# Folding the attention matrix into the output projection of layer 0, and a new order with a deeper ring in layer 1 of a two-layer graph kernel

### What is the reference?

```python
# layer 0, attention (8 heads of 32), feature map elu + 1
q, k = feature_map(x @ wq + bq), feature_map(x @ wk + bk);  v = x @ wv + bv
kv = einsum('blhd,blhe->bhde', k, v);  k_sum = sum(k, axis=1)
qkv = einsum('blhd,bhde->blhe', q, kv)
normalizer = einsum('blhd,bhd->blh', q, k_sum) + 1e-06
out = (qkv / normalizer[..., None]).reshape(b, l, 256) @ wo + bo
# layer 1, mixer
x = x + xf                                   # xf: attention
h = layernorm(x, norm_g, norm_b)             # the inner norm
return x + gelu(h @ w_fc1 + b_fc1) @ w_fc2 + b_fc2
# layer 1, experts: router relu(f @ router_w1 + b1) @ router_w2, six experts of three products, two chosen
# both layers, neighbour sum: segment_sum(msgs * weight, dst)
```

### What does the change do?

In layer 0, the masked matrix `kvd` is transposed and multiplied with the output weights once (`fold_tensor`, `fold_scalar`), and the result takes the place of those weights. The query features are divided by the normaliser directly (`oT = qf * rn`, in `norm_vector`), and the product with `kvd` in each group is gone. VectorE's two additions of the attention's rows (`y_vector`) move from the end of the turn to before the last (bias) product of the experts is added.

In layer 1, the one-hot ring has four steps and is built three steps ahead. VectorE takes steps 0 / 1 to 3 / 4 and 5 in the three gaps of `second_vector`, where it took 0 and 1 / 2 to 5 / none. TensorE multiplies the router's first matrix before the transposes of the inner norm, and waits for the last sum of the turn before behind those transposes and no longer at the start.

```diff
-RINGS = 3
-HOT = RINGS * (BATCH + 2)
-AHEAD = 2 * BATCH
+RINGS = (3, 4)
+HOT = max(RINGS[0] * (BATCH + 2), RINGS[1] * BATCH)
+AHEAD = 3 * BATCH
...
     def norm_vector(dve, g):
         dve.wait_ge(s["norm"], g + 1)
         chain.link(nc.vector.tensor_scalar(rn, halves(3), 1e-6, None, ALU.add))
         nc.vector.reciprocal(rn, rn).then_inc(s["rn"], 1)
-
-    def o_vector(dve, g):
-        dve.wait_ge(s["o"], g + 1)
         dve.wait_ge(s["rn"], g + 1)
-        nc.vector.tensor_tensor(oT, halves(3), rn, ALU.mult).then_inc(s["oT"], 1)
+        nc.vector.tensor_tensor(oT, qf, rn, ALU.mult).then_inc(s["oT"], 1)
...
+    def fold_scalar(act, part):
+        act.wait_ge(s["kvo"], part + 1)
+        to = kvd if part == 0 else m.w[:, 4, :, :]
+        nc.scalar.copy(to, ps[:, 4, 0:to.shape[1] * to.shape[2]].rearrange("p (h e) -> p h e", h=2)).then_inc(s["kvo_sb"], 1)
...
-    def o_tensor(pe, g):
-        pe.wait_ge(s["rn"], g + 1)
+    def fold_tensor(pe, part):
+        if part == 0:
+            pe.wait_ge(s["diag"], 4)
+        else:
+            pe.wait_ge(s["kvo_sb"], 1)
         for h in range(2):
-            last = nc.tensor.matmul(ps[:, 3, h * GN:(h + 1) * GN], kvd[:, h, :], qf[:, h, :], start=True, stop=True)
-        last.then_inc(s["o"], 1)
+            if part == 0:
+                last = nc.tensor.transpose(ps[:, 4, h * P:(h + 1) * P], kvd[:, h, :], m.ident[:, :])
+            else:
+                last = nc.tensor.matmul(ps[:, 4, h * D:(h + 1) * D], kvd[:, h, :], m.w[:, 4, h, :], start=True, stop=True)
+        last.then_inc(s["kvo"], 1)
...
@@ second_tensor
         if turns is not None:
             pe.wait_ge(e["h"], turns * E1)
             pe.wait_ge(e["h2"], turns * E1)
-            pe.wait_ge(e["added"], turns * (E1 + 1))
...
         between(3)
         pe.wait_ge(s["hT"], 2 * g + 2)
+        if turns is not None:
+            pe.wait_ge(e["added"], turns * (E1 + 1))
...
@@ group_sums: build, vector, tensor
+    rings = RINGS[layer]
+    ahead = rings - 1
...
-            dve.wait_ge(summed, f * (SLOTS * PRODUCTS) + (LEAD + (slot + 1 - RINGS) * PRODUCTS))
+            dve.wait_ge(summed, f * (SLOTS * PRODUCTS) + (LEAD + (slot + 1 - rings) * PRODUCTS))
...
-        build(dve, f, slot + AHEAD // BATCH, first and slot + AHEAD // BATCH < RINGS)
+        build(dve, f, slot + ahead, first and slot + ahead < rings)
...
@@ experts: vector, turn
-                mix["second_vector"](dve, g + 1, lambda n: [slot(i) for i in ((0, 1), (2, 3, 4, 5), ())[n]])
+                mix["second_vector"](dve, g + 1, lambda n: [slot(i) for i in ((0,), (1, 2, 3), (4, 5))[n]])
...
                     elif n == 5:
                         beside["norm_vector"](dve, g + 2)
-                    elif n == 7:
-                        beside["o_vector"](dve, g + 2)
+                    elif n == 8:
+                        beside["y_vector"](dve, g + 2, g * 2 + 5)
                 dve.wait_ge(s["y"], g * YS + n + 1)
...
             for n in at_end:
                 slot(n)
-            if beside and fed:
-                beside["y_vector"](dve, g + 2, g * 2 + 5)
...
@@ experts: tensor, turn
-            if mix and not last_turn:
-                mix["second_tensor"](pe, g + 1, lambda n: [slot(i) for i in ((0,), (1,), (2, 3), (4,), (), (), (5,), ())[n]], g)
-            pe.wait_ge(s["xT"], g + 1)
-            pe.wait_ge(s["cT"], g)
-            if layer == 1:
+            def router_hidden():
+                pe.wait_ge(s["xT"], g + 1)
+                pe.wait_ge(s["cT"], g)
                 for h in range(2):
                     last = nc.tensor.matmul(ps[:, 1, 16:16 + GN], rw[:, h, :], xT[:, h, :], start=h == 0, stop=h == 1)
                 last.then_inc(s["rh"], 1)
+            if mix and not last_turn:
+                def between(n):
+                    for i in ((0,), (1,), (2, 3), (4,), (), (), (5,), ())[n]:
+                        slot(i)
+                    if n == 2:
+                        router_hidden()
+                mix["second_tensor"](pe, g + 1, between, g)
...
                     elif step == 4:
                         beside["norm_tensor"](pe, g + 2)
-                    elif step == 6:
-                        beside["o_tensor"](pe, g + 2)
                     elif step == 7:
                         beside["y_tensor"](pe, g + 2)
```

### What does the profiler show before the change?

How to read it: one execution, slowest core, us unless ns; L and a number is a source line. 1 busy time by engine, 2 the same in 40 slices (tenths; PEclk the granted TensorE clock), 3 DMA queues, 4 the chain that set the end, 5 groups by cost and what they waited for, 6 DMA issues and landing times. The chain is left out here.

```text
span 4962.1 us, 81947 instructions
## 1 busy us (share of the span) xinstructions
PE 4567.0 (92%) x23804; PEld 3952.4 (80%) x23804; DVE 2915.2 (59%) x9378; ACT 934.9 (19%) x1916; POOL 2695.3 (54%) x2741
## 2 busy tenths in 40 slices
PE   7997778899999999999999899999999999999997
PEld 6887667788888888888888678878787878888886
DVE  5979944677667677767776444444444443444442
ACT  0000021122212112112112022222222222222222
POOL 4766422566666666666662666555555555555630
PEclk7979999999999999999999999999999999999998
DMA  3000041333333333333331533232323333232320
GB/s 90 1 1 1 7 140 40 92 105 101 103 103 101 102 104 101 103 101 101 102 102 54 159 93 101 88 100 87 98 90 97 91 93 96 89 98 88 94 72 8
DMA packets 208070, 421.43 MB, mean 85 GB/s; under 512 B 63810, under 2 KB 124386, under 8 KB 207714
## 3 DMA queue, kind: packets, MB, share of 16 engines
q0 software_dynamic: 115200, 314.73, 21.8%
q1 hardware_dynamic: 85169, 77.10, 5.0%
q10 hardware_dynamic: 7344, 26.12, 1.5%
HBM read 372.46 MB, written 45.31 MB: 84 GB/s over the span
## 5 line engine op out<-in xcount | busy, mean ns | idle before, releaser
L1785 POOL DMA_INDIRECT gather_region<-table,idx_stage x2400 | 2297.8, 957 | 1555.9 <-PE ps L1862 692.2
L1862 PE MATMUL ps<-gather_region,acc 128*125 128x257 f32 (+1 forms) x4800 | 1203.1, 394 | 78.2 <-DVE acc L1816 71.9
L1862 PEld LDWEIGHTS ps<-gather_region,acc 128*125 128x125 f32 x4800 | 913.8, 194 | 236.3 <-DVE acc L1816 83.4
L2649 PE MATMUL ps<-work,acc 128*128 128x250 f32 x4000 | 907.1, 376 | 4.4 <-ACT work L2497 4.4
L1816 DVE TENSOR_SCALAR acc<-iota_free,gather_region 128x125 f32<-128x125 f32 x2416 | 681.2, 358 | 319.0 <-issue 134.2
L2649 PEld LDWEIGHTS ps<-work,acc 128*128 128x128 f32 x4000 | 750.5, 191 | 86.0 <-ACT work L2497 3.6
L2412 DVE SCALAR_TENSOR_TENSOR x_res<-ps,work,x_res 125x256 f32 (+1 forms) x700 | 303.7, 475 | 645.3 <-PE ps L273 643.9
L2497 ACT ACTIVATE work<-ps,col_bias 128x250 f32<-128x250 f32 x1000 | 414.4, 466 | 1419.7 <-PE ps L2649 1419.2
L273 PE MATMUL ps<-acc,work 128*125 128x256 f32 x2800 | 660.8, 379 | 0.0
L273 PEld LDWEIGHTS ps<-acc,work 128*125 128x125 f32 x2800 | 525.5, 188 | 75.1
L409 POOL TENSOR_TENSOR acc<-acc 128x900 f32<-128x900 bf16 (+1 forms) x228 | 373.3, 1659 | 219.6 <-PE ps L659 178.7
(11 more groups left out here) (307 smaller groups left out, 3813.5 us busy)
## 6 DMA issues: line engine op xcount, KB each, us to landing
gather_region<-table,idx_stage POOLq DMA_INDIRECT x2400, 2.8
window_blocks<-gather_region SPq DMA_DIRECT2D x102, 250.0 KB, 2.2
gather_region<-window_blocks ACTq DMA_DIRECT2D x51, 500.0 KB, 3.9
table<-work SPq DMA_DIRECT2D x50, 250.0 KB
x_res<-in_x SPq DMA_DIRECT2D x5, 1250.0 KB
acc<-table SPq DMA_DIRECT2D x25, 250.0 KB
out<-x_res SPq DMA_DIRECT2D x25, 250.0 KB
acc<-in_L_ffn_expert_w SPq DMA_DIRECT2D x3, 1536.0 KB
```

Of the source, the lines that this page charges most:

```text
L1785: nc.gpsimd.indirect_dma_start(out=m.long_rows[:, n % LONG, 0:D], out_offset=None, in_=m.table[layer], in_offset=bass.IndirectOffsetOnAxis ...
L1862: nc.tensor.matmul(m.ps[0:T, 6 + k, 0:width], m.long_hot[:, slot % RINGS * PRODUCTS + j, :], m.long_rows[:, n % LONG, 0:width], start=n % ...
L2649: last = nc.tensor.matmul(ps[:, bank, o * GN:(o + 1) * GN], w[:, at + e, h, o * P:(o + 1) * P], of[:, h, :], start=h == 0, stop=h == 1)
```

### How fast was the old version?

| | |
|---|---|
| median of 3 runs | 4968.11 us (4956.14 to 4982.83) |
| profiled execution | 4963.8 us, span 4962.1 us, granted clock 0.959 |
| TensorE busy (matmul / weight load) | 4567.0 us (92%) / 3952.4 us (80%) |
| VectorE busy | 2915.2 us (59%) |
| GpSimd busy | 2695.3 us (54%) |
| ScalarE busy | 934.9 us (19%) |
| TensorE, 1250 to 1800 us (layer 0 turns) | 521.68 of 550 us, VectorE 394.37 |
| TensorE, 3400 to 4000 us (layer 1 turns) | 568.96 of 600 us, VectorE 263.84 |

### Faster or slower?

The kernel now needs 3.7% less time.

| | before | changed |
|---|---|---|
| median | 4972.08 us (4 runs, 4956.14 to 4982.83) | 4785.08 us (4 runs, 4783.17 to 4797.03) |
| profiled execution: span | 4962.1 us | 4781.4 us |
| TensorE busy | 4567.0 us | 4488.6 us |
| VectorE busy | 2915.2 us | 2909.4 us |
| granted clock, whole span | 0.959 | 0.967 |

The ratio is 0.9631 (95% interval 0.96 to 0.9663): 187 us faster, where the forecast, made when the median before stood at 4968 us, was 126 us. The new time lies under the range's low end of 4800 us. The granted clock is the clock that the chip allowed TensorE, as a share of 2.4 GHz.

A forecast was written before the change was run, and what follows sets the result against it. TensorE's records and its waits for VectorE were taken to set the turns; about 80 us in layer 0 and 55 in layer 1 sum to 135 us, a little taken off for new waits: 4842 us, range 4800 to 4895 us.

The forecast's parts named there:

- What counts is therefore TensorE's records and its waits: Turns of both layers: TensorE, 92% busy, sets the pace; a turn is lengthened where it stands idle for VectorE.
- The removed product, its wait and the output projection's wait for VectorE's scaling, 52 us: Layer 0: four records fewer in each of 25 groups, 22 us; reciprocal wait 7.6 us and projection wait 22.9 us go.
- The two additions moved away from the end of the layer 0 turn, 30 us: Layer 0 turn start: about 1.4 us less before the one-hot matrices in some 21 turns, 30 us.
- Layer 1's waits for the inner norm and for the last sum of the turn before, 55 of 75 us: Layer 1: last-sum wait (21.6 us) goes, norm wait (53.1 us) shrinks; 55 us counted, as TensorE meets the norm earlier.
- The way to the slower side: VectorE's serial steps set the turn; freed time returns as waits, router 2 us a turn later: 4995 us; slower, chance 0.02.

### Why was the prediction wrong: every wait was priced by its own length?

The direction, the places and most terms were right. The forecast added up idle time and records to 135 us, took 9 off, and said 4842 us; measured were 187 us and 4785.08 us. **The main cause of the gain is TensorE waiting less for VectorE: its idle time in the turns fell by 96 us. More came than forecast because behind the long waits TensorE had also run slowly, and most of these slow stretches went when the waits became shorter: the granted clock stood at 1.2 GHz, half of its 2.4, for 64.8 us of layer 0's turns and 88.7 us of layer 1's before, and for 13.7 and 23.9 us after.** At half rate that is 26 and 32 us, 58 in all, which the sum did not have.

The account for the 24 turns of each layer:

| | layer 0 | layer 1 |
|---|---|---|
| less idle time of TensorE | 40 us | 56 us |
| halved clock (difference / 2) | 26 us | 32 us |
| 88 records less, 0.21 us each (estimate) | 19 us | |
| sum | 85 us | 88 us |
| measured | 95.7 us | 85.4 us |
| forecast | 80 us | 55 us |

In layer 0 the idle time fell by 20 us less than the forecast had summed, the clock gave 26 us that it did not have, and 11 us are open. In layer 1 the idle time fell as forecast, and the clock came on top.

Point by point:

- *"What counts is therefore TensorE's records and its waits"*: this step failed. It counted a wait as the idle time in the list of waits, and put the speed of the records behind it at the full clock. The row of the timeline that the forecast quoted for a wait of 2.65 us says that the eight records behind it took 2.60 us; elsewhere in the same turn they took 1.90. That was the sign, and it was not read. The test: idle products, whose results nobody reads, were put into those waits of the kernel before, and no work was made to end earlier. Layer 0's turns became 28.3 us shorter with 220 records more, and none of the 19 stretches at the halved clock was left. In layer 1 the same trick gave 15.8 us; 9 halved stretches now stood at the start of the turn, where 3 had been. A second sign needs no edit of the layer: the same layer 0 code ran once, in a kernel with another layer 1, with 20.4 us more at the halved clock and 1.4 us more idle time, and its turns took 11.5 us longer; half of 20.4 and 1.4 make 11.6.
- *The removed product, its wait and the output projection's wait for VectorE's scaling, 52 us*: right. With the product with the masked matrix alone put back, layer 0's turns took 49.7 us more. Its waits of up to 1.0 us were followed by no halved stretch. The 11 us by which layer 0's account is short seem to lie here: putting the product back costs 49.7 us, of which idle time (22.8 us) and records (19 us), less 3.5 us of halved clock, explain 38. The rest is in TensorE's busy time. Records in a row overlap (in the timeline a line of 1.90 us is followed by the next 1.74 us after its start), and a wait takes this overlap away; that is the likely cause, not shown apart.
- *The two additions moved away from the end of the layer 0 turn, 30 us*: right in sum, wrong in its parts. The wait for one-hot matrices at the turn's start was to fall by 1.4 us a turn and fell by 0.7 (53.8 to 39.2 us in 21 waits). VectorE reaches its next operation, the router's first, only after coming round the loop, and that idle time grew. The idle time ahead of the router's first VectorE operation, by what ended it (us, times), before:

```profile
  issue: 58.7, 21
```

  and in the changed kernel:

```profile
  issue: 72.1, 21
```

  That is 2.80 us a turn before and 3.43 after, so 0.6 of the 1.4 us went there. In each of these turns the trace has a transfer on an instruction queue (q14) that began about 2 us, at most 2.7, before the operation; that VectorE stood waiting for its own instructions is likely and not shown. With the additions put back at the end, layer 0 lost 28.2 us: 15.4 of waiting and 13.7 of halved clock. The forecast of 30 us was met by luck, half of it by a cause that it did not have.
- *Layer 1's waits for the inner norm and for the last sum of the turn before, 55 of 75 us*: the waits fell by 60 us in the turns (norm 52.8 to 14.5, last sum 21.6 to 0), and 5 us came back as waits for one-hot matrices, so 55 us as forecast. The clock's 32 us came on top. Nearly all of it hangs on VectorE's order and the deeper ring: with both put back, layer 1 lost 80 of its 85 us although TensorE kept its new order. Which of the two counts, and what the router's earlier product gives, no run separates. With the wait for the last sum alone put back at the front of the turn, layer 1 took 12 us more; executions of the same layer 1 code differ by 13 (1880.5 to 1893.6 us), so the worth of that move is open.
- *The way to the slower side*, freed time returning as waits on VectorE's serial steps: in the changed kernel hardly seen, with those 5 us. It may show where idle products took halved stretches away at the start of layer 1's turn: the norm's wait grew from 13.7 to 24.4 us and the turns kept their length.

What stays open: which waits the fall of the clock follows. With the additions put back at the turn's end 12 of 21 waits of 2.3 to 2.8 us were followed by it, in the kernel before 19 of 21 of the same size, and the same layer 0 code had 4, 5 and 10 such stretches in three kernels. So part of the spread between executions is this. The clock's share in layer 1, 32 us, is an account that closes within 3 us there and within 8 in the other runs, not a term isolated by a run.

### What carries over to other kernels?

When TensorE waits a few microseconds in every turn of a loop, compare the same product right behind the wait and later in the turn; if it is slower, the wait costs more than its length, and shortening it a little can return more than it shortens. Where a wait cannot be shortened, idle products in it can pay: here they made the kernel before 60 us faster (4980.13 to 4920.07 us in one series), and filling one more place gave nothing further (4927.5 us). A slow stretch just ahead of a wait that another engine ends may be nearly free: one run that removed such stretches lengthened the wait by 10.7 us and left the turns as long. So look at what stands behind the wait, not only at the clock's mean, which moved only from 0.959 to 0.967.

### What did the runs show of the hardware?

Waits of 2.2 to 2.8 us, once in a turn of 75 us with TensorE busy otherwise, were followed by a granted clock of one half for 3.4 us in 19 of 21 turns; waits of 1.8 to 2.2 us in the changed kernel in 4 of 21, and in 5 and 10 of 21 in two kernels with the same layer 0 code. Two short waits on end (0.39 and 0.98 us) were followed by it in 12 turns of layer 1 in one run. The cost in layer 0 was half of the halved time: with idle products in the waits of the kernel before, 64.8 us of halved time and 42.8 us of idle time went, 46 us of records came (220 at an estimated 0.21 us), and the turns were 28.3 us shorter. VectorE stood 2.8 us a turn with nothing in the profile to wait for when its loop began anew, and 3.4 us when its turn's last operations had been taken away; a transfer on an instruction queue began about 2 us before the end of that time in each of the 21 turns.
